# Pairing 64-row products on the two row halves of TensorE's array in a state space core

## What was changed

X and B: both near taps are issued first, then X's far tap on rows 0 to 63 and B's on rows 64 to 127. C and the gate: C's near tap, then C's far tap on rows 64 to 127, then the gate's product on rows 0 to 63. For that the upper rows of `xq` are loaded from one token earlier (513 columns instead of 512), and `wk[:,k,1,:]` holds the far tap's weights in both halves. The wait for the bank of B comes before X's far tap, and the wait for `hB` before C's.

```diff
--- before.py
+++ after.py
@@ -1824,7 +1824,7 @@
                 pZ.before(sp,i,2)
                 rows=slice(q*64,q*64+64)
                 sp.dma_start(xq[0:64,q,:],xs[rows,bass.ds(b*PADT+j*T,T+2)]).then_inc(x_in[q],16)
-                sp.dma_start(xq[64:128,q,2:T+2],xs[rows,bass.ds(b*PADT+j*T+1,T)]).then_inc(x_in[q],16)
+                sp.dma_start(xq[64:128,q,1:T+2],xs[rows,bass.ds(b*PADT+j*T,T+1)]).then_inc(x_in[q],16)
                 dtt.before(sp,i,2)
                 stepped.before(sp,i,2)
                 sp.dma_start(dtx[:,q,:],dt[q*16:q*16+16,bass.ds(b*TOK+j*T,T)].unsqueeze(1).broadcast_to([16,8,T])).then_inc(d_in[q],16)
@@ -1868,17 +1868,24 @@
 
                 if part==0:
                     pe.wait_ge(x_in[q],(i-q)*16+32)
-                    for k,(p,bank,free) in enumerate(((pX,0,hC),(pB,1,hZ))):
-                        free.of(pe,i-1)
-                        taps(k,q,bank).then_inc(p.sem,1)
+                    hC.of(pe,i-1)
+                    near(0,q,0)
+                    hZ.of(pe,i-1)
+                    near(1,q,1)
+                    far(0,q,0,0).then_inc(pX.sem,1)
+                    far(1,q,1,64).then_inc(pB.sem,1)
                 else:
                     hX.of(pe,i)
-                    taps(2,q,0).then_inc(pC.sem,1)
+                    near(2,q,0)
                     hB.of(pe,i)
+                    far(2,q,0,64).then_inc(pC.sem,1)
                     TE.matmul(pj[1][:,:],wzs[:,:],xq[0:64,q,2:T+2],start=True,stop=True).then_inc(pZ.sem,1)
-            def taps(k,q,bank):
+            def near(k,q,bank):
                 TE.matmul(pj[bank][:,:],wk[:,k,0,:],xq[:,q,2:T+2],start=True,stop=False)
-                return TE.matmul(pj[bank][:,:],wk[0:64,k,1,:],xq[0:64,q,0:T],start=False,stop=True)
+            def far(k,q,bank,row):
+
+                at=0 if row==0 else 1
+                return TE.matmul(pj[bank][:,:],wk[row:row+64,k,1,:],xq[row:row+64,q,at:at+T],start=False,stop=True)
             def segments(i,q,part):
                 if part==0: rs.of(pe,i)
                 for c in range(part*2,part*2+2):
@@ -2005,7 +2012,7 @@
             for k in range(3):
                 V.tensor_tensor(wk[0:64,k,0,:],raw[0:64,k,:],cws[0:64,k*3+2,:],ALU.mult)
                 V.tensor_tensor(wk[64:128,k,0,:],raw[64:128,k,:],cws[64:128,k*3+1,:],ALU.mult)
-                V.tensor_tensor(wk[0:64,k,1,:],raw[0:64,k,:],cws[0:64,k*3,:],ALU.mult)
+                V.tensor_tensor(wk[:,k,1,:],raw[:,k,:],cws[:,k*3,:],ALU.mult)
             V.tensor_scalar(arow[:,:],arow[:,:],-1.0,None,ALU.mult)
             V.tensor_scalar(acol[:,:],acol[:,:],-1.0,None,ALU.mult)
             V.tensor_scalar(hb[:,:],hb[:,:],0.5,None,ALU.mult)
```

## What the kernel has to compute

```python
def _mamba2(u, W_in, conv_w, conv_b, dt_bias, A_log, D, rms_w, W_out):
    zxbcdt = u @ W_in
    z = zxbcdt[..., :DIN]
    xBC = zxbcdt[..., DIN:DIN + CONV_CH]
    dt = jax.nn.softplus(zxbcdt[..., -NH:] + dt_bias)
    # depthwise causal convolution with DCONV = 3 taps
    conv = jax.lax.conv_general_dilated(xBC.transpose(0, 2, 1), conv_w, (1,), [(DCONV - 1, 0)], ...)
    xBC = jax.nn.silu(conv + conv_b[None, :, None]).transpose(0, 2, 1)
    xs = xBC[..., :DIN].reshape(b, l, NH, HEADDIM)
    Bm = xBC[..., DIN:DIN + DSTATE]
    Cm = xBC[..., DIN + DSTATE:]
    A = -jnp.exp(A_log)
    y = _ssd(xs * dt[..., None], dt * A, Bm, Cm, CHUNK)
    y = y + xs * D[None, None, :, None]
    y = y.reshape(b, l, DIN) * jax.nn.silu(z)
    y = y * jax.lax.rsqrt(jnp.mean(y * y, -1, keepdims=True) + 1e-05) * rms_w
    return y @ W_out
```

## The kernel as it stood

| | us |
|---|---|
| time, median of 3 runs | 17368.49 (17367.58 to 17377.16) |
| span of the profiled execution | 17426.8 |
| TensorE busy in the whole span | 7461.3 (43%) |
| VectorE busy | 7713.6 (44%) |
| ScalarE busy | 4721.6 (27%) |
| GpSimd busy | 9344.7 (54%) |

### One profiled run, no edit

The page is one execution under the profiler, slowest core; times in us unless marked ns, Lnnn a source line. Parts: engine busy times, 40 slices in busy tenths (PEclk is TensorE's granted clock), DMA queues, the critical chain, the costliest instruction groups (busy, mean ns, idle before and its releaser), DMA issues. The chain is left out here.

```text
span 17426.8 us, 241397 instructions
## 1 busy us (share of the span) xinstructions
PE 7461.3 (43%) x88554; PEld 4136.0 (24%) x88554; DVE 7713.6 (44%) x12057; ACT 4721.6 (27%) x8158; POOL 9344.7 (54%) x9875
## 2 busy tenths in 40 slices
PE   0179821145122212247899999772122112212216
PEld 0123310123111101123455555331011111101115
DVE  9979566653111111156788888531111111111116
ACT  0123233322001101147656555641011101100104
POOL 0012477777777777770000100157777777777765
PEclk9589855567566656678899999976566556656658
DMA  1011221144222222244211111543222222222227
GB/s 48 0 48 46 66 59 20 20 103 126 57 55 62 62 51 59 61 123 147 68 47 49 49 47 46 159 114 69 51 59 62 58 53 61 62 55 55 62 64 230
DMA packets 945362, 1191.11 MB, mean 68 GB/s; under 512 B 370932, under 2 KB 586068, under 8 KB 925140
## 3 DMA queue, kind: packets, MB, share of 16 engines
q1 hardware_dynamic: 397108, 576.10, 10.4%
q10 hardware_dynamic: 225888, 444.68, 7.5%
q0 software_dynamic: 321600, 158.99, 7.2%
HBM read 655.68 MB, written 523.25 MB: 68 GB/s over the span
## 5 line engine op out<-in xcount | busy, mean ns | idle before, releaser
L1007 POOL DMA_INDIRECT g_got<-table,g_ring x8192 | 7747.1, 946 | 2518.0 <-issue 2487.2
L1310 DVE TENSOR_TENSOR g_z<-g_gs,g_wide 128x512 f32<-128x512 f32 x64 | 44.0, 688 | 5366.3 <-DMA g_gs<-rows 5366.3
L1048 PE MATMUL g_ffn<-g_xn,g_w 128*128 128x512 f32 x1024 | 557.8, 688 | 3969.8 <-ACT g_hid L1062 3942.7
L1048 PE MATMUL g0s_turn<-g_xn,g_w 128*128 128x512 f32 x1024 | 555.8, 687 | 2671.3 <-ACT g0s_ei L1062 2670.1
L1266 ACT ACTIVATE g_wide<-g_z 128x512 f32<-128x512 f32 x64 | 38.5, 601 | 6085.4 <-DVE g_z L1310 6085.4
L573 POOL DMA_INDIRECT m2b_got<-dst,k_blki x256 | 243.9, 953 | 2197.5 <-DVE m2b_le L585 2137.2
L1048 PEld LDWEIGHTS g_ffn<-g_xn,g_w 128*128 128x128 f32 x1024 | 190.8, 215 | 4290.8 <-ACT g_hid L1062 4195.9
L1048 PEld LDWEIGHTS g0s_turn<-g_xn,g_w 128*128 128x128 f32 x1024 | 189.9, 215 | 2991.0 <-ACT g0s_ei L1062 2923.1
L573 POOL DMA_INDIRECT cb_got<-dst,k_blki x256 | 251.4, 982 | 724.2 <-DVE cb_le L585 661.1
L953 POOL DMA_INDIRECT ad<-h_hs,k_start_row x512 | 501.5, 979 | 256.1 <-issue 147.3
L311 DVE TENSOR_TENSOR g0s_keys<-g0s_keys,g_wide 128x1024 f32<-128x1024 f32 (+1 forms) x354 | 460.2, 1300 | 356.2 <-ACT g_wide L449 356.2
(11 more groups left out here) (446 smaller groups left out, 19869.7 us busy)
## 6 DMA issues: line engine op xcount, KB each, us to landing
g_got<-table,g_ring POOLq DMA_INDIRECT x8192
ffn<-g_y ACTq DMA_DIRECT2D x128, 1024.0 KB, 4.9
g_yin<-ffn SPq DMA_DIRECT2D x128, 1024.0 KB, 6.6
rows<-g_got SPq DMA_DIRECT2D x512, 192.0 KB, 1.9
g_gs<-rows ACTq DMA_DIRECT2D x64, 1536.0 KB, 6.3
state<-g_out ACTq DMA_DIRECT2D x64, 1536.0 KB, 5.4
h_x<-x SPq DMA_DIRECT2D x128, 256.0 KB
xn<-h_xn ACTq DMA_DIRECT2D x128, 256.0 KB
```

What stands on the lines that cost most here:

```text
L1007: pool.indirect_dma_start(self.got[:,par,k,:],None,self.table,bass.IndirectOffsetOnAxis(ap=self.ring[:,par,k:k+1].bitcast(u32),axis=0)).th ...
L1048: TE.matmul(self.hP[:,f,:],self.w1[:,e,f*P:f*P+P],self.xs[:,par,:],start=True,stop=True).then_inc(self.up,1)
```

## A guess before measuring

TensorE was taken to bound the core stage, with VectorE close behind; 1.0 to 2.0 us saved a unit gives 130 to 255 us, of which 50 to 70%, about 120 us, arrives: 17,250 us, range 17,140 to 17,360.

## Measured

The kernel now needs 0.7% less time.

The kernel took 17,248.0 us in the median of four runs (17,227.2 to 17,268.3) against 17,368.0 before: a ratio of 0.993, with a 95% interval of 0.9916 to 0.9944, or 120 us less. The new trace has a span of 17,253.5 us.

What follows compares the result with a forecast made beforehand.

Steps and rivals of the forecast that it cites:

- TensorE bounds the stage before the change: State space core, 128 units of about 19.3 us: TensorE sets the time, busy 386.6 of 400 us, VectorE 349.9.
- A pair saves between one pass and one whole product: Two 512-column products on different row halves: 0.45 us saved if the queue issues in order, otherwise 0.95 us.
- 28 ns for a pass of 32 columns: Small 32-row products: a sixteenth of 0.45 us would be 28 ns; 10 ns each shows tiles run side by side.
- 1.0 to 2.0 us a unit at TensorE, 50 to 70% of it arrives: Core stage: two pairs and adjacent near taps save 130 to 255 us of TensorE over 128 units; about 120 us arrives.
- VectorE limits what arrives: Core stage: VectorE, idle about a tenth of it, lets at most some 250 us go, not all released by TensorE.
- Slower through the lower clock: TensorE, waiting in each unit, gets its lower clock more often, products take twice as long: about 17,420 us; slower 0.10.
- The order of the waits: X's product ends later and C's far tap waits for B's halves; both eat into slack of ScalarE, no size given.

## Review

### Why the prediction was right in its time, and where its steps were off

**The main cause.** The kernel became 120 us faster because two pairs of 64-row products in each of 128 units run at the same time on the two row halves of TensorE's array. With the new order kept and both products of each pair on the same half, the kernel took 17,348.9 us, against 17,248.0 with the overlap and 17,368 before: about 100 of the 120 us are the overlap and 20 the order.

**"TensorE bounds the stage before the change": right.** TensorE was busy 386.6 of 400 us. With VectorE relieved by half of its product for M, the undisturbed unit of the old kernel was 18.37 us, against 18.27 and 18.43 us in its two traces (a unit is undisturbed when it touches no stretch at the lower clock).

**"A pair saves between one pass and one whole product": the upper end holds.** The fear was that the queue issues in order, so that the second product would overlap only the second pass of the first. The trace shows the gate's product starting within 10 ns of C's far tap in both passes, and a pair takes 1.06 us where two products took 1.91 us (new order, same half). The prediction's about 0.45 us for one pass is 0.43 us in the records. Its 28 ns for a pass of 32 columns on the whole array was an estimate from that; in the trace of before, the 64-column passes on the whole array (L1890) start 56 ns apart, so 28 ns for half the columns fits, against the 10 ns of the 32-row products. No run put those on one row group, so that they run side by side is read from the starts; for the 64-row products a run shows it.

**"1.0 to 2.0 us a unit at TensorE, 50 to 70% of it arrives": the saving was at the top, the arriving share just below the range.** The unit's steps on TensorE, in us, each the median over undisturbed units, so that they do not add up exactly; "before" is the second trace of that kernel:

| | before | new order, no overlap | X and B paired | after |
|---|---|---|---|---|
| up to the group of C with B | 8.29 | 8.27 | 8.32 | 8.35 |
| group of C with B | 1.49 | 1.62 | 1.84 | 2.21 |
| X and B | 4.22 | 3.82 | 2.97 | 2.97 |
| states, to C's near tap | 1.22 | 1.22 | 1.42 | 1.42 |
| C and the gate | 2.97 | 2.97 | 2.97 | 2.22 |
| unit | 18.27 | 17.97 | 17.63 | 17.21 |

The four products and the order save 1.25 + 0.75 = 2.00 us, 256 us over 128 units: 0.85 us for the pair of X and B, 0.75 us for that of C and the gate, and 0.40 us for the near taps back to back, where the prediction had up to 0.95 us for each pair and 0.1 us for the order. Of these 0.72 us are lost again in the group of C with B and 0.20 us in the way to C's near tap; the unit is 1.06 us shorter, 136 us over 128 units. The measured 120 us are 47% of the 256. Stops and the lower clock took the rest: what the 127 periods last beyond 127 undisturbed units is 43 us in the second trace of before (2363 - 2320) and 89 us after (2275 - 2186); in the first trace of before it was 94 us. So the forecast of 17,250 us met the measured 17,248 in part by luck: a saving at the top of its range and a share below its range cancelled.

**"VectorE limits what arrives": not shown, and not what bounds the time.** VectorE did come close, 1845.8 of 2000 us busy, with no long wait left. (The prediction put its idle time before at a tenth of the stage, 250 us; 349.9 busy of 400 us is an eighth, some 308 us.) Relieving it took 0.38 us off the undisturbed unit, 49 us over 128 units, but did not make the new kernel faster: 17,258.7 us. What took the rest of the saving, and what the prediction's sum does not have, is the stops of TensorE itself. The group of C with B is 128 small matmuls with 128 weight loads, and in a run without a stop it needs 1.09 us from first to last start; after the change the mean was 2.00 us, against 1.49 before. Nothing inside the group waits on a semaphore.

**What the stops are.** In the record of DMA packets the instruction queue (q8) brings blocks of 16,384 bytes, 620 in the whole execution after the change and 560 in the run with 128 TensorE instructions less a unit, and TensorE's gaps of over 0.3 us end 1.3 to 1.5 us after such a block has landed (quartiles in the kernel after 1.36 and 1.50 us; for random moments the median is 2.1 us, with 10% under 0.4 and 10% over 3.8). Their sum between 8600 and 10,600 us was 54 and 34 us in the two traces before, 48 us with the new order alone, 68 us with X and B paired and 83 us after. The reading is that TensorE waits there for instructions, and more so when it asks for the same instructions in less time. The timing of the blocks speaks for it, but no run changed the supply alone, so it is argued and not shown. The blocks themselves did not travel longer: 1.01 us in the median after, 0.98 to 1.07 us before. The gap in this timeline of the new kernel is one such stop, behind the small products that read the states:

```profile
9623.20 2.06 PE L1928 MATMUL m_YO<-m_C,m_ST 32*32 32x32 f32 x128
...
9626.67 3.55 PE L1893 MATMUL m_sg<-m_R,m_after 128*128 128x512 f32 x4 [1.41 <-issue]
```

Most blocks have no such gap behind them: 478 landed in the 2000 us, and TensorE had 85 gaps. But the gaps were up to 2.2 us long and together 4% of the stretch (83 us).

**Fewer instructions in the worst place did not help either.** With half as many instructions for the group, it fell to 1.19 us and the undisturbed unit to 16.91 us. But TensorE then waited 39 us for VectorE's scan, where it had waited 0.2 us, the stops without a wait before the products that read the states rose from 16.1 to 40.6 us, the time at the lower clock rose from 99 to 144 us in the stage, and the kernel took 17,251.6 us. So both reliefs, of VectorE and of the queue, shortened the undisturbed unit by 0.3 to 0.4 us, and both gave most of it back in stops and at the lower clock: the 127 periods last 126 and 111 us beyond 127 undisturbed units, against 89 us in the kernel after. Relieving VectorE and the queue at once was not tried, and why the stops grow as the unit shrinks stays open.

**"Slower through the lower clock": the loss did not come.** Each of the 23 low stretches in the new kernel's trace between 8500 and 10,700 us begins within 2 us of the end of a gap of 0.65 us or more on TensorE; of the 58 gaps of that size, 33 have no such stretch beside them. The four 512-column matmuls in the fence above took 3.55 us, most of it in one (granted clock 0.53 from 9628 to 9630 us), against 1.98 us at the full clock. Where a stretch covers two passes whole, they start 0.85 us apart instead of 0.43, which is the "twice as long" of the prediction. The stretches add up to 99 us of the stage, against 67 and 155 us in two traces of the kernel before, so the change cost at most some 16 us by them (half of 99 - 67), and whether it cost any is not clear.

**The order of the waits: not free, 0.3 us a unit.** The prediction had X's later end and the new wait for B's halves "eat into slack of ScalarE", at no price. That C's near tap waits for X's tanh costs 0.20 us a unit. The new wait for B's halves costs another 0.10 us: C's far tap starts 1.16 us after C's near tap and not 1.06 us, right after the tanh of B. Together that is 38 us over 128 units. Pairing X with B alone took 17,330.2 us, 19 us under the new order without overlap; pairing C with the gate on top took off 82 us more. The saving at the engine was nearly equal (0.85 and 0.75 us), and what came through to the undisturbed unit is not far apart (0.34 and 0.42 us). In the traces, one for each kernel, the time at the lower clock rose from 51 to 113 us with the first pair and not with the second (99 us), which goes the way of the difference in time.

### What to carry to other kernels

Products of 64 rows that stand next to each other can be put on different row halves: here two of 512 columns then cost what one did (1.06 us, against 1.91 us on one half), and the extra price is duplicated weights and data in the other half. Here the two products of a pair also wrote to different PSUM banks; one bank for both was not tried. When an engine's queue holds hundreds of small instructions a unit, look for gaps that wait for nothing, and leave room for them in the forecast: here they took 34 and 54 us of 2000 before the change, 83 us after it, and 107 and 116 us in the two relieved kernels after, with 99, 108 and 144 us of the stage at the lower clock in these three. Before counting on a cap by the next engine, relieve that engine in an experiment; here that changed the undisturbed unit and not the time.

### What was unexpected of the hardware

- Gaps in a stream of small matmuls that wait for nothing end about 1.4 us after a 16,384-byte block of instructions has landed. They took 34 and 54 us of 2000 in two traces before the change and 83 us after it.
- Two products on different row halves overlap in both passes of a 32-bit product: starts within 10 ns, 1.06 us for the pair against 1.91 us on one half.
- Relieving VectorE by some 1.15 us a unit made the old kernel 100 us slower (17,470.4 us), with 238 us of the core stage at the lower clock (0.5) against 67 and 155, though its undisturbed unit was unchanged.
- The first trace of the kernel before was 78 us longer than the second (17,426.8 and 17,348.5 us), and 73.6 us of that lay in the core stage, with more gaps (54 against 34 us) and more time at the lower clock (155 against 67 us).
